# Taking the last block's statistics from PSUM, ahead of its eviction

### Which function is being tuned?

```python
def _layernorm(x, axis=-1, eps=1e-5):
    m = jnp.mean(x, axis=axis, keepdims=True)
    v = jnp.var(x, axis=axis, keepdims=True)
    return (x - m) / jnp.sqrt(v + eps)

x = u                                        # (2, 8192, 4096)
y = irfft(rfft(x, 2 * L) * rfft(K, 2 * L))[..., :L]   # S4 kernel K, along the 4096 columns
x = _layernorm(x + y + D[0] * x)
base = einsum('bsi,oi->bso', x, W) + b       # W is 4096 x 4096
gates = softmax(einsum('bsi,ei->bse', x, Wr))
lora = einsum('bser,eor->bseo', einsum('bsi,eri->bser', x, A), Bm)
f = base + einsum('bse,bseo->bso', gates * 2.0, lora)
x = _layernorm(x + f)
```

### Which lines change?

For the last column block of the second pass the statistics read the PSUM bank itself and wait for the matmuls instead of the eviction. The eviction of that block is issued on ScalarE behind the logarithm and the exponential. The product `v1e * EPS` is formed once per row group, where `v1e` is made, and goes into the logarithm as its bias; the `scalar_tensor_tensor` that added it to the variance is dropped, in both passes. VectorE's passes (q = 0, 2, which don't read the last column block) no longer wait for the eviction.

```diff
-        v1e, vcol, rs8, nb8 = (ln2c[:, 8 * i:8 * i + 8] for i in range(4))
+        v1e, v1p, rs8, nb8 = (ln2c[:, 8 * i:8 * i + 8] for i in range(4))
...
                 V.tensor_sub(v1e[:, 4 * (h % 2):4 * (h % 2) + 4], cv[:, EX4], cv[:, MSQ]).then_inc(v_var, 1)
+                V.wait_ge(v_var, h + 1)
+                own(V.tensor_scalar_mul(v1p[:, 4 * (h % 2):4 * (h % 2) + 4], v1e[:, 4 * (h % 2):4 * (h % 2) + 4], EPS),
+                    last=False)
...
             def stats(p, os, tb):
-                V.wait_ge(a_ev, o_count(p, os, tb))
-                V.bn_stats(bnbuf[:, tb * 48 + os * 6:tb * 48 + os * 6 + 6], scr_of(tb, os)).then_inc(v_bn, 1)
+
+                if p == 1 and os == 7:
+                    V.wait_ge(pe_o, o_count(p, os, tb))
+                    src = ps[tb][:, :]
+                else:
+                    V.wait_ge(a_ev, o_count(p, os, tb))
+                    src = scr_of(tb, os)
+                V.bn_stats(bnbuf[:, tb * 48 + os * 6:tb * 48 + os * 6 + 6], src).then_inc(v_bn, 1)
 
             def ln2_aggr(p, tb):
                 V.wait_ge(v_bn, o_count(p, 7, tb))
-                own(V.bn_aggr(bnagg[:, 2 * tb:2 * tb + 2], bnbuf[:, tb * 48:(tb + 1) * 48]), last=False)
-                self_done()
-                V.scalar_tensor_tensor(vcol[:, tb:tb + 1], v1e[:, tb:tb + 1], EPS, bnagg[:, 2 * tb + 1:2 * tb + 2],
-                                       OP.mult, OP.add).then_inc(v_l2, 1)
+                V.bn_aggr(bnagg[:, 2 * tb:2 * tb + 2], bnbuf[:, tb * 48:(tb + 1) * 48]).then_inc(v_l2, 1)
...
                 V.scalar_tensor_tensor(nb8[:, tb:tb + 1], bnagg[:, 2 * tb:2 * tb + 1], -1.0, rs8[:, tb:tb + 1],
                                        OP.mult, OP.mult).then_inc(v_nb, 1)
-                V.wait_ge(a_ev, o_count(1, 7, tb))
...
             def ln2_scal(p, tb):
                 S.wait_ge(v_l2, 8 * p + tb + 1)
-                S.activation(vcol[:, tb:tb + 1], vcol[:, tb:tb + 1], AF.Ln).then_inc(a_l2, 1)
+                S.activation(rs8[:, tb:tb + 1], bnagg[:, 2 * tb + 1:2 * tb + 2], AF.Ln,
+                             bias=v1p[:, tb:tb + 1]).then_inc(a_l2, 1)
                 S.wait_ge(a_l2, 16 * p + 2 * tb + 1)
-                S.activation(rs8[:, tb:tb + 1], vcol[:, tb:tb + 1], AF.Exp, scale=-0.5).then_inc(a_l2, 1)
+                S.activation(rs8[:, tb:tb + 1], rs8[:, tb:tb + 1], AF.Exp, scale=-0.5).then_inc(a_l2, 1)
...
                         if p == 1:
                             S.wait_ge(v_nm, 8 * os + tb + 1)
+                        if p == 1 and os == 7:
+                            ln2_scal(p, tb)
                         S.copy(scr_of(tb, os), ps[tb][:, :]).then_inc(a_ev, 1)
                         if p == 1 and os == 7:
-                            ln2_scal(p, tb)
                             tail(tb)
```

### What does the profiler show before the change?

The page is one execution under the profiler, slowest core; times in us unless marked ns, Lnnn a source line. Parts: engine busy times, 40 slices in busy tenths (PEclk is TensorE's granted clock), DMA queues, the critical chain, the costliest instruction groups (busy, mean ns, idle before and its releaser), DMA issues.

```text
span 1126.9 us, 14131 instructions; the slowest of 8 cores (1125.4 to 1126.9 us)
## 1 busy us (share of the span) xinstructions
PE 1096.6 (97%) x5092; PEld 507.4 (45%) x5092; DVE 337.4 (30%) x641; ACT 226.3 (20%) x437; POOL 163.8 (15%) x227
## 2 busy tenths in 40 slices
PE   7899999999999999999999999999999999999995
PEld 7544444444444444444443434444444444444442
DVE  4688722020202020201059874303030303030343
ACT  2465401010101010101057540101010101010243
POOL 4145110000000000000045511000000000000000
PEclk9999999999999999999999999999999999999998
DMA  8997046444444444444159705976565656564098
GB/s 139 169 170 131 2 62 111 79 71 77 73 77 75 75 77 75 76 75 77 19 79 170 128 1 143 204 124 126 98 114 112 111 115 107 119 105 103 15 294 289
DMA packets 37171, 120.19 MB, mean 107 GB/s; under 512 B 4880, under 2 KB 6128, under 8 KB 35056
## 3 DMA queue, kind: packets, MB, share of 16 engines
q0 software_dynamic: 22192, 84.82, 46.6%
q1 hardware_dynamic: 14912, 34.47, 9.4%
HBM read 170.53 MB, written 33.55 MB: 181 GB/s over the span
## 4 chain that ended last, share of the span: by engine, by line
PE 89%; DVE 5%; issue 3%; ACT 2%; POOL 1%; DMA 0%; DVEq 0%; SPq 0%; ACTq 0%; POOLq 0%
PE ps L777 86%; PE ps L314 2%; DVE acc L459 1%; DVE R L436 1%; POOL acc L1022 1%; ACT sqd L654 1%; DVE R L477 1%; DVE R L431 0%; DVE acc L448 0%; DMA e_sb<-E 0%; ACT sqp L647 0%; ACT sqp L666 0%; DVE band L272 0%; ACT carry L640 0%; PE ps L881 0%
## 5 line engine op out<-in xcount | busy, mean ns | idle before, releaser
L777 PE MATMUL ps<-wr,R 128*128 128x512 bf16 x3136 | 694.0, 379 | 0.0
L777 PEld LDWEIGHTS ps<-wr,R 128*128 128x128 bf16 x3136 | 306.4, 98 | 370.7 <-issue 2.7
L532 DVE BATCH_NORM_STATS2 bnbuf<-scr 128x6 f32<-128x512 bf16 x128 | 88.2, 693 | 604.8 <-ACT scr L767 604.6
L767 ACT CAST scr<-ps 128x512 bf16<-128x512 f32 x128 | 75.0, 586 | 750.2 <-PE ps L777 750.2
L777 PE MATMUL ps<-R 128*128 128x512 bf16 x960 | 215.4, 379 | 0.0
L777 PEld LDWEIGHTS ps<-R 128*128 128x128 bf16 x960 | 94.0, 98 | 113.2
L998 POOL DMA_DIRECT2D wr<-w x98 | 52.4, 542 | 573.8 <-PE ps L777 571.7
L1022 POOL TENSOR_TENSOR acc<-acc,sqp 128x512 f32<-128x512 f32 x56 | 73.9, 1320 | 58.9 <-ACT sqp L647 57.6
L547 DVE TENSOR_SCALAR R<-scr,bnagg,ln2c 128x512 f32<-128x512 bf16 x64 | 33.0, 541 | 75.3 <-DMA o<-R 75.1
L777 PE MATMUL ps<-R,band0b 128*128 128x512 bf16 x128 | 48.0, 379 | 1.8 <-DVE R L436 1.5
L431 DVE CAST R<-ps 128x512 bf16<-128x512 f32 x64 | 43.8, 685 | 10.2 <-PE ps L777 10.0
(11 more groups left out here) (170 smaller groups left out, 397.3 us busy)
## 6 DMA issues: line engine op xcount, KB each, us to landing
wr<-w POOLq DMA_DIRECT2D x98, 512.0 KB, 6.3
R<-u POOLq DMA_DIRECT2D x16, 1024.0 KB, 32.1
o<-R SPq DMA_DIRECT2D x64, 256.0 KB, 7.5
R<-w POOLq DMA_DIRECT2D x30, 512.0 KB, 7.5
o<-R SPq DMA_DIRECT2D x20, 512.0 KB, 5.4
o<-wr SPq DMA_DIRECT2D x12, 512.0 KB, 5.5
masks<-levels SPq DMA_DIRECT2D x1, 512.0 KB, 5.4
auxb<-lora_bias POOLq DMA_DIRECT2D x15, 34.0 KB, 7.1
```

Source lines behind the costliest of these rows:

```text
L532: V.bn_stats(bnbuf[:, tb * 48 + os * 6:tb * 48 + os * 6 + 6], scr_of(tb, os)).then_inc(v_bn, 1)
L767: S.copy(scr_of(tb, os), ps[tb][:, :]).then_inc(a_ev, 1)
L777: return T.matmul(out, lhsT, rhs, start=start, stop=stop)
```

### What were the times without the change?

| what | value |
|---|---|
| median of 3 executions | 1128.15 us (1127.44 to 1128.24) |
| profiled execution: its time, its span | 1127.94 us, 1126.9 us |
| TensorE matmul busy | 1096.6 us (97%) |
| VectorE busy | 337.4 us (30%) |
| ScalarE busy | 226.3 us (20%) |
| chain that ended last, by engine | PE 89%, DVE 5%, issue 3%, ACT 2% |
| stores of the tail, KB each, us to landing | 512.0, 5.4 to 5.5 |

### What did the forecast say?

TensorE was taken to set the pace overall, with the change acting behind it and in the exposed end. Earlier statistics and the dropped step were to bring the end 0.85 us sooner, giving 1127.3 us, range 1126.3 to 1128.3.

### What happened to the run time?

Run time stayed within half a per cent, down by 0.19%.

The changed kernel takes 1126.38 us, the median of 20 executions, against 1127.73 for the kernel before, timed beside it in as many. The ratio of their times is 0.9981, with a 95% interval of 0.9975 to 0.9988: 1.4 to 2.8 us are saved. The ratio leaves out the slow executions, one of the kernel before and two of the changed one, which took over 1250 us. Four others of the kernel before lay between 1129.1 and 1132.9 us and weigh in the ratio; the two medians differ by 1.35 us.

The account below looks back on a forecast made before the run.

Parts of the forecast that it names:

- 0.85, all of it at the end: Behind the last matmul: an earlier first store moves the end with it, by 0.7 to 0.95 us, say 0.85.
- the same within 0.2%: Whole kernel: time within 0.2% of before, chance 0.93; faster by over 0.2% had 0.05, slower 0.02.
- the step's 0.25 us: Exposed end: dropping the scalar_tensor_tensor saves 0.16 and a handoff of 0.09, so 0.25 us.
- beside matmuls: Four chains: the added multiplication by EPS is one short VectorE step in each, running beside matmuls.
- its alternative on the slower side: Statistics from float32 PSUM cost 0.7, four EPS steps of 0.25 on TensorE's path 1.0; against 0.85, 1129.0 us.
- 0.7 to 0.95 us: Exposed end: ScalarE's first pass starts 0.7 sooner, VectorE's 0.93; the end moves 0.7 to 0.95 us.
- the prediction's fear that they take twice as long: Exposed end, slower side: statistics from float32 PSUM take about twice as long, costing 0.7 us; expected length was near 0.69.

### Why was the prediction wrong: half of the gain was not in its sum?

**The main cause.** The change saves time in two places. At the turn of the two passes, where TensorE makes the second pass's convolution, the dropped scalar_tensor_tensor shortens that convolution by 1.26 us, of which 0.41 is given back where the new product with EPS is formed; at the end the earlier statistics and the dropped step save 0.60 (medians of the cores in the profiled executions). Together that is 1.45 us, against 1.35 between the measured medians and a ratio of 0.9981 (0.9975 to 0.9988). The prediction gave 0.85, all of it at the end, and called the time most likely the same within 0.2%: the gain is real beyond its measurement and larger than forecast. That 1126.38 still lies just inside the range of 1126.3 to 1128.3 is luck, since the sum has no term for the turn.

**The step that failed: the dropped step was priced at the end alone.** The prediction had the change act only in the last column block, and counted the step's 0.25 us once, behind the last matmul. The diff drops it from a function that both passes use. For the first pass's rows that function runs in the convolution of the second pass, eight times, and there VectorE sets the pace. The page of the kernel before hints at it in VectorE's busy tenths over 40 slices of the span, with 5, 9 and 8 in the middle:

```profile
DVE  4688722020202020201059874303030303030343
```

The busy time by stretch of the kernel before shows it (us; PE, PEld, DVE, ACT, POOL; clock, DMA share, GB/s):

```profile
590.00:616.00 26.00, 24.39 (x108) 9.99 (x107) 23.98 (x50) 19.89 (x49) 14.02 (x12) 1.00 1.02 167
```

In it VectorE is busy for 23.98 of 26 us. Over the whole kernel it is busy for 30%, and TensorE for 97%; it was this average that hid the stage. Even here TensorE's row (24.39) is fuller than VectorE's, so busy time alone doesn't say who waits for whom. The chain of waits tells more: whom TensorE waited for in that stretch (us in total, times, longest), in the kernel before

```profile
PE ps L777 <- ACT carry L640: 1.5, 3, 1.0
```

and in the changed kernel

```profile
PE ps L784 <- ACT carry L645: 0.8, 1, 0.8
```

TensorE waits by name for ScalarE's eviction of the carry, the state that one step of the convolution hands to the next. The listed waits shrink by 0.7 of the 1.26 us; the view names no others. But ahead of the carry stand, in ScalarE's program, squares of what VectorE has copied out of PSUM. In the kernel before the first of them waited 0.59 us for VectorE's copy (0.37 in most other steps), and was done 0.31 before VectorE came to add it to its sum:

```profile
599.70 0.63 ACT L654 ACTIVATE sqd<-R 128x512 bf16<-128x512 bf16 x1 [0.59 <-DVE R L436]
...
600.64 0.68 DVE L448 TENSOR_TENSOR acc<-acc,sqd 128x512 f32<-128x512 f32 x1
```

That VectorE's time is what counts was shown by an experiment: with the dropped step run again on VectorE, its result unused and ScalarE's path left as in the changed kernel, the convolution grew by 1.39 us (23.28 to 24.67), and TensorE's wait came back:

```profile
PE ps L788 <- ACT carry L649: 1.6, 3, 1.0
```

The step's own record is 0.16 us, but it occupied 0.29 of VectorE's time: it had to wait for the aggregate's result, and the next copy behind it. From the aggregate's start to the copy it was 0.57 with the step and 0.28 without. Eight such slots are 2.3 us, of which TensorE gained 1.26. The rest is lost to the next wait: in the changed kernel the same two operations stand like this:

```profile
600.04 0.63 ACT L659 ACTIVATE sqd<-R 128x512 bf16<-128x512 bf16 x1
...
600.84 0.69 DVE L448 TENSOR_TENSOR acc<-acc,sqd 128x512 f32<-128x512 f32 x1
```

VectorE's copy (600.08, 0.63 long) is over at 600.71 and the square at 600.67, and VectorE stands idle for 0.13 before the sum (0.12 to 0.16 in each of these steps). So it is now the square that the sum waits for, and the typical step of the convolution, from aggregate to aggregate, fell by 0.14 only, from 2.38 to 2.24. This is read from the times; no run tested it. TensorE's own pace is not much faster: just ahead of this stage the 20 weight loads of two steps take 4.32. In the changed kernel one of the convolution's five stretches of 20 loads came down to that, and the others take 4.41 to 5.31.

The Trainium skill's page "VectorE: DVE Perf Modes" has this in its section "Rules for kernel authors": for chained VectorE operations "Minimize op *count*, not sems". On the count the trace agrees, with 0.29 us for an operation of one column; on the semaphores it decides nothing, since the operation and its wait (0.10 idle behind the aggregate, 599.83 to 599.93) went together.

**The added product with EPS was called harmless, and is on TensorE's path.** The prediction put it "beside matmuls" at no cost; only its alternative on the slower side let it lie on TensorE's path, at 0.25 in each of four chains. Formed once in each of the four row groups, it costs nothing in the first pass (518.16 before, 518.15 after), 0.14 beside the third row group's chain and 0.27 beside the fourth's. In the fourth's, TensorE waits for the end of that chain on VectorE, the tile of the gates. In the stretch from 678 to 690 us the kernel before shows no such wait in the chain of waits (us in total, times, longest), and the changed kernel has

```profile
PE ps L888 <- DVE at L524: 0.3, 1, 0.3
```

The 20 weight loads around it take 4.41 to 4.42 us in all three kernels that have the product, whatever else of the change was undone; in the kernel that has only the earlier statistics and the later eviction, and no product, they take 4.15, as before. The 0.14 comes and goes with the product in the same way, without a wait that names it. Moving the product behind the step that TensorE waits for was not tried.

**The end was priced right, as far as it can be told.** The prediction said 0.7 to 0.95 us. VectorE's first normalising pass starts 0.98 sooner and ScalarE's 0.76; the last packet of the stores comes 0.83 sooner after the last weight load (11.80 to 10.97, medians of the cores), and the span's end 0.60. The kernel with the dropped step run again in the first pass has the same end, and there the span's end comes 0.81 sooner (12.58 to 11.77). With the earlier statistics and the later eviction alone it is 0.76, with the step dropped and the statistics behind the eviction again 0.28. The cores differ by about 1.0 us in this stage in one execution, so that both parts together gave less than their sum (0.60 and 0.81) can't be told from scatter. The statistics read from PSUM take 699 ns against 693 from the evicted copy, so the prediction's fear that they take twice as long is out.

One term there was a little off: the logarithm, which now takes its bias from a column in memory, got longer. The kernel before, the logarithm:

```profile
L705 ACT ACTIVATE ln2c<-ln2c 128x1 f32<-128x1 f32 x16 | 3.1, 195 | 13.0 <-DVE ln2c L538 13.0
```

and the changed kernel:

```profile
L710 ACT ACTIVATE ln2c<-bnagg,ln2c 128x1 f32<-128x1 f32 x16 | 4.6, 287 | 32.7 <-DVE bnagg L545 32.7
```

So 0.09 us of the 0.25 for the dropped step go back. The Trainium skill's page "ScalarE: Activation LUTs", section "What ACT_TABLE_LOAD costs", says that each operand that is a pointer to one column adds about 93 ns to an ACTIVATE; the trace agrees, with 92.

**What stays open.** In the changed kernel's profiled execution two of the eight cores lost 2.0 us once, near 720 us, and these two were its slowest. There a normalising pass on VectorE waited for a store to free its buffer, and the addition of the identity to a weight tile, behind it in VectorE's order, kept TensorE waiting:

```profile
PE ps L784 <- DVE R L531: 1.8, 1, 1.8
```

In the profiles of the kernel before and of the three kernels that undo or alter a part of the change, the rest of the second pass lost at most 0.1 us on any core. Whether the change makes the wait likelier, or only that execution had it, isn't settled. Where it happens it takes from the gain, since the slowest core counts.

### What carries over to other kernels?

When a helper is changed, price it at every place that calls it, in the stage where it runs: the same step was worth about 0.3 us at the exposed end and 1.26 in a convolution that VectorE paces. Look for such stages in the slices and in busy time by stretch, since the share over the whole span (30% here) doesn't show them. And what a small operation takes of a full engine is the change in the distance between the starts of its neighbours, with and without it (0.29 us here), and not its own record (0.16). That is the most that dropping it can give: here 0.14 of it came through in a typical step, since the next wait took over.

### What did the hardware show that was not expected?

VectorE began the copy out of PSUM 0.28 us after the start of an aggregate whose record lasts 0.36, so the records of two independent operations overlap by 0.08 there, while the step that depended on the aggregate began 0.46 after that start (599.47 to 599.93). A dependent operation of 160 ns thus cost VectorE 0.29 us.
